# A Mamba block with a quantised FFN on one core: the chunk states as three split products

## The diff under test

The state product becomes a split pass. ScalarE writes `xw_hi` (each pair) and `b_hi` (each group), GpSimd writes `xw_lo`, VectorE `b_lo`. On TensorE the first half of z moves ahead of the states and the second half between the states and the product with C. VectorE's second `scores` moves ahead of the scan. GpSimd's loop over pairs is written out for a group, the squares are put into `zs` in one instruction, and SiLU of x moves behind the high part of slot 0. To make room, some buffers share memory.

```diff
+        b_hi = sb("b_hi", [P, NCH - 1, P], F32R)
+        b_lo = sb("b_lo", [P, NCH - 1, P], F32R)
...
+        xw = b_T[:, :].rearrange("p (c n) -> p c n", c=NCH)
+        xw_hi = sb("xw_hi", [P, NCH - 1, P], F32R)
+        xw_lo = sb("xw_lo", [P, NCH - 1, P], F32R)
...
-                for half in (1, 0):
-                    yh = ys[:, bass.ds(p * SEQ + half * HALF, HALF)]
-                    ins = eng.tensor_tensor(ysq[:, half * HALF:(half + 1) * HALF], yh, yh, ALU.mult)
-                ins.then_inc(y_squared, 1)
+                eng.tensor_tensor(zs[:, :], y, y, ALU.mult).then_inc(y_squared, 1)
...
+            def low_xw(q):
+                pool.wait_ge(xw_hi_ready, q + 1)
+                eng.tensor_tensor(xw_lo[:, :, :], xw[:, 0:NCH - 1, :], xw_hi[:, :, :].bitcast(F32), ALU.subtract).then_inc(xw_lo_ready, 1)
+
+            def group(g):
+                for p in range(PPG):
+                    if p > 0:
+                        sum_y(g, p - 1)
+                    low_xw(g * PPG + p)
+                    if p > 0:
+                        square_y(g, p - 1)
+                    if followed(g, p, 2):
+                        split_lo(1, slot_no(g, p) + 1)
+                    if followed(g, p):
+                        split_lo(0, slot_no(g, p) + 1)
+                sum_y(g, PPG - 1)
+                square_y(g, PPG - 1)
...
+            def keep_b_hi(n):
+                for half in range(2):
+                    cs = slice(half * CPB, min((half + 1) * CPB, NCH - 1))
+                    act.wait_ge(b_turned, n * 2 + half + 1)
+                    eng.activation(b_hi[:, cs, :], ps_t[:, half, :].rearrange("p (c n) -> p c n", c=CPB)[:, 0:cs.stop - cs.start, :],
+                                   ACT.Copy).then_inc(b_hi_ready, 1)
...
                 if followed(g, p):
                     tap(0)
+                act.wait_ge(xs_ready, q * 2 + 2)
+                eng.activation(xw_hi[:, :, :], xw[:, 0:NCH - 1, :], ACT.Copy).then_inc(xw_hi_ready, 1)
...
-                act.wait_ge(y_gated, START + q)
+                act.wait_ge(sq_added, START + q)
...
-                    if half == 0 and followed(g, p):
-                        silu(x_next, conv_no(g, p))
                 if followed(g, p):
                     split_hi(0, slot_no(g, p) + 1)
+                    silu(x_next, conv_no(g, p))
...
+                scores(1)
                 dve.wait_ge(yoff_done, START + q)
                 dve.wait_ge(states_ready, q * 2 + 1)
...
-                scores(1)
...
                 def new_states(chunks):
                     for c in chunks:
-                        ins = eng.matmul(fn[:, c * CH:(c + 1) * CH], b_nat[:, c, :], xw[:, c, :], start=True, stop=True)
+                        for n, (b, w) in enumerate(((b_hi, xw_hi), (b_hi, xw_lo), (b_lo, xw_hi))):
+                            ins = eng.matmul(fn[:, c * CH:(c + 1) * CH], b[:, c, :], w[:, c, :], start=(n == 0), stop=(n == 2))
                     ins.then_inc(states_ready, 1)
 
+                pe.wait_ge(xs_ready, q * 2 + 1)
+                project(ps_t, 0, slot_no(g, p), (0,))
                 pe.wait_ge(ffn_added, 8)
                 pe.wait_ge(yoff_scaled, START + q)
-                pe.wait_ge(xs_ready, q * 2 + 1)
+                pe.wait_ge(xw_lo_ready, q + 1)
                 new_states(range(CPB))
+                new_states(range(CPB, NCH - 1))
                 pe.wait_ge(xs_ready, q * 2 + 2)
-                new_states(range(CPB, NCH - 1))
-                project(ps_t, 0, slot_no(g, p), (0,))
+                project(ps_t, 0, slot_no(g, p), (1,))
 
                 pe.wait_ge(s_step, q * 13 + 13)
...
                 ins.then_inc(yoff_done, 1)
-                project(ps_t, 0, slot_no(g, p), (1,))
```

More of the change, by code:

```diff
@@ L64, in mamba_ffn_kernel @@
         xc = sb("xc", [P, 2, SEQ])
-        bg = sb("bg", [P, 2, SEQ])
         xT = [sb("xT0", [P, SEQ])[:, :], xc[:, 0, :]]
@@ L68, in mamba_ffn_kernel @@
         c_T = xc[:, 1, :]
-        b_nat = bg[:, 0, :].rearrange("p (c n) -> p c n", c=NCH)
-        g_T = bg[:, 1, :]
+        g_T = sb("g_T", [P, SEQ])
+        b_hi = sb("b_hi", [P, NCH - 1, P], F32R)
+        b_lo = sb("b_lo", [P, NCH - 1, P], F32R)
         vec = [sb(f"vec{s}", [P, VEC]) for s in range(2)]
@@ L75, in mamba_ffn_kernel @@
         yoff = sb("yoff", [P, SEQ])
-        ysq = sb("ysq", [P, SEQ])
         sqs = sb("sqs", [P, SEQ])
@@ L80, in mamba_ffn_kernel @@
         xs = sb("xs", [P, NCH, P])
-        xw = sb("xw", [P, NCH, P])
+        xw = b_T[:, :].rearrange("p (c n) -> p c n", c=NCH)
+        xw_hi = sb("xw_hi", [P, NCH - 1, P], F32R)
+        xw_lo = sb("xw_lo", [P, NCH - 1, P], F32R)
         st = sb("st", [P, NCH - 1, P])
@@ L95, in mamba_ffn_kernel @@
         rs = sb("rs", [P, 5, 8])
-        dpar = sb("dpar", [P, 2, PAIRS])
-        te, tu = (t[:, :, :].rearrange("p c n -> p (c n)") for t in (xs, xw))
+        dpar = ys[:, SEQ * PPG - 2 * PAIRS:].rearrange("p (k q) -> p k q", k=2)
+        te, tu = xs[:, :, :].rearrange("p c n -> p (c n)"), xc[:, 0, :]
+        rates = tu.rearrange("p (c n) -> p c n", c=NCH)
         tt = ys[:, 0:PAIRS * VEC]
@@ L103, in mamba_ffn_kernel @@
         ffn_w = [ys[:, 4224 + kt * HID:4224 + (kt + 1) * HID] for kt in range(KT)]
-        ffn_z = bg[:, :, :].rearrange("p t (k o) -> p (t k) o", o=HID)
-        ffn_s = xc[:, :, :].rearrange("p t (k o) -> p (t k) o", o=HID)
+        ffn_z = xc[:, :, :].rearrange("p t (k o) -> p (t k) o", o=HID)
+        ffn_s = [t.rearrange("p (k o) -> p k o", o=HID) for t in (g_T[:, :], ys[:, 4224 + KT * HID:4224 + KT * HID + SEQ])]
         ffn_inv = rows[:, :, :, :, :].rearrange("p b h c i -> p b (h c i)")
@@ L132, in mamba_ffn_kernel @@
         raw_scale_in, inv_ready, inv_out = sem("raw_scale_in"), sem("inv_ready"), sem("inv_out")
-        inv_in, zp_in, scale_in, ffn_in = sem("inv_in"), sem("zp_in"), sem("scale_in"), [sem(f"ffn_in{kt}") for kt in range(KT)]
+        inv_in, zp_in, scale_in, ffn_in = sem("inv_in"), sem("zp_in"), [sem(f"scale_in{t}") for t in range(2)], [sem(f"ffn_in{kt}") for kt in range(KT)]
         raw_in = [sem(f"raw_in{s}") for s in range(2)]
@@ L159, in mamba_ffn_kernel @@
         yoff_scaled, res_added = sem("yoff_scaled"), sem("res_added")
+        xw_hi_ready, xw_lo_ready, b_hi_ready = sem("xw_hi_ready"), sem("xw_lo_ready"), sem("b_hi_ready")
         y_summed, y_gated, y_squared, sq_added = sem("y_summed"), sem("y_gated"), sem("y_squared"), sem("sq_added")
@@ L213, in load_ffn, with load_scales @@
                 sp.dma_start(ffn_w[kt], w_ffn[kt * P:(kt + 1) * P, :]).then_inc(ffn_in[kt], 16)
-            def load_scales(dst, src, landed):
+            def load_scales(dst, src, landed, k0=0, kn=KT):
                 by_block = src.rearrange("(k j) o -> j k o", k=KT)
@@ L219, in load_scales @@
                     rows_j = slice(j * QUANT_GROUP, (j + 1) * QUANT_GROUP)
-                    sp.dma_start(dst[rows_j, :, :], by_block[j].unsqueeze(0).to_broadcast([QUANT_GROUP, KT, HID])).then_inc(landed, 16)
+                    sp.dma_start(dst[rows_j, :, :], by_block[j][k0:k0 + kn, :].unsqueeze(0).to_broadcast([QUANT_GROUP, kn, HID])).then_inc(landed, 16)
             load_scales(ffn_z, q_zp, zp_in)
@@ L230, in _ @@
             load_ffn(3)
-            load_scales(ffn_s, q_scale, scale_in)
+            for t in range(2):
+                load_scales(ffn_s[t], q_scale, scale_in[t], 2 * t, 2)
             load_cpar(0, 0)
@@ L237, in _ @@
             sp.dma_start(dpar[:, 1, :], norm_w).then_inc(par_in, 16)
-            sp.dma_start(ysq[:, 0:HID], b_ffn.to_broadcast([P, HID])).then_inc(bias_in, 16)
+            sp.dma_start(wo_raw[:, :], b_ffn.to_broadcast([P, HID])).then_inc(bias_in, 16)
             sp.wait_ge(dt_step, 10)
@@ L278, in pair @@
                 sp.wait_ge(wo_lo_ready, START + q)
+                sp.wait_ge(bias_added, 8)
                 sp.dma_start(wo_raw[:, :], w_out[bass.ds(q * P, P), :]).then_inc(wo_in, 16)
@@ L353, in rescale @@
                 pool.wait_ge(ffn_clip, kt + 1)
-                pool.wait_ge(scale_in, KT * 16)
-                eng.tensor_tensor(w, w, ffn_s[:, kt, :], ALU.mult).then_inc(ffn_deq, 1)
+                pool.wait_ge(scale_in[kt // 2], KT * 16)
+                eng.tensor_tensor(w, w, ffn_s[kt // 2][:, kt % 2, :], ALU.mult).then_inc(ffn_deq, 1)
             def ffn_low(kt):
@@ L378, in _ @@
             for i in range(8):
-                eng.tensor_tensor(acc[:, i, :], acc[:, i, :], ysq[:, 0:HID], ALU.add).then_inc(bias_added, 1)
+                eng.tensor_tensor(acc[:, i, :], acc[:, i, :], wo_raw[:, :], ALU.add).then_inc(bias_added, 1)
             pool.wait_ge(ffn_quant, 8)
@@ L384, in _, with sum_y @@
             split_lo(0, 2)
[L386 to L394, removed]
+            def sum_y(g, p):
+                q = g * PPG + p
                 pool.wait_ge(res_added, START + q + 2)
-                y_off = ys[:, bass.ds(p * SEQ + CH, SEQ - CH)]
+                y_off = ys[:, p * SEQ + CH:(p + 1) * SEQ]
```

(38 more changed lines are left out.)

## What the kernel has to compute

```python
zxbcdt = hidden_states @ in_proj_w.T
...
xs = x * dt[..., None]
...
decay_states = jnp.exp(A_cumsum[..., -1:] - A_cumsum)
states = jnp.einsum('bckhn,bhck,bckhd->bchdn', B, decay_states, xs)
...
Y_off = jnp.einsum('bckhn,bchdn,bhck->bckhd', C, states, state_decay)
y = (Y_diag + Y_off).reshape(b, l + pad, NH, HD) + D_res
...
y = y * jax.nn.silu(gate)
```

## Where the time went without the edit

| of the profiled execution | |
|---|---|
| its own time | 1645.6 us |
| span of the profile | 1643.9 us |
| TensorE matmul (PE) busy | 1608.6 us, 98% |
| TensorE weight load (PEld) busy | 1363.6 us, 83% |
| VectorE (DVE) busy | 1233.9 us, 75% |
| ScalarE (ACT) busy | 1001.5 us, 61% |
| GpSimd (POOL) busy | 801.4 us, 49% |
| TensorE's share of the chain that ended last | 92% |
| of it the state products, L1120 | 6% |
| granted TensorE clock, mean | 0.999 |

### Its profile

The page is one execution under the profiler, slowest core; times in us unless marked ns, Lnnn a source line. Parts: engine busy times, 40 slices in busy tenths (PEclk is TensorE's granted clock), DMA queues, the critical chain, the costliest instruction groups (busy, mean ns, idle before and its releaser), DMA issues.

```text
span 1643.9 us, 33148 instructions
## 1 busy us (share of the span) xinstructions
PE 1608.6 (98%) x9852; PEld 1363.6 (83%) x9852; DVE 1233.9 (75%) x2233; ACT 1001.5 (61%) x1973; POOL 801.4 (49%) x502
## 2 busy tenths in 40 slices
PE   4899999999999999999999999999999999999999
PEld 4688888888888888888888888888888888888887
DVE  6778874888758885588857888488874888658873
ACT  4467762777437773477636775367753777447762
POOL 4536660566405763076613676047650567306752
PEclk9999999999999999999999999999999999999999
DMA  7343421343304442044312442124330434203521
GB/s 190 92 119 104 125 57 35 90 119 99 82 12 105 109 103 61 22 121 114 84 48 59 105 121 58 48 69 132 104 85 0 110 101 118 61 19 103 130 60 52
DMA packets 95750, 140.85 MB, mean 86 GB/s; under 512 B 35696, under 2 KB 35824, under 8 KB 95600
## 3 DMA queue, kind: packets, MB, share of 16 engines
q1 hardware_dynamic: 95008, 139.94, 32.0%
q10 hardware_dynamic: 720, 0.62, 0.2%
HBM read 135.18 MB, written 5.34 MB: 85 GB/s over the span
## 4 chain that ended last, share of the span: by engine, by line
PE 92%; DVE 3%; DMA 1%; issue 1%; ACT 1%; POOL 0%; SPq 0%; DVEq 0%; ACTq 0%; POOLq 0%
PE ps L956 44%; PE ps L1179 19%; PE ps L1144 7%; PE ps L1133 6%; PE ps L1120 6%; PE ps L1102 4%; PE ps L1064 3%; DVE y_lo L903 1%; PE ps L1007 1%; PE ps L975 1%; DVE b_T L686 1%; PE ps L1163 1%; DMA rows<-inverse_scales 1%; DMA inverse_scales<-inv_raw 0%; PE ps L966 0%
## 5 line engine op out<-in xcount | busy, mean ns | idle before, releaser
L335 POOL TENSOR_TENSOR w_lo<-w_raw,w_hi 128x512 fp32r<-128x512 f32 x145 | 189.0, 1306 | 680.1 <-ACT w_hi L443 661.7
L956 PE MATMUL ps<-xn_hi,w_hi 128*128 128x512 f32 x1160 | 471.9, 407 | 2.8 <-POOL w_lo L335 2.8
L956 PE MATMUL ps<-xn_hi,w_lo 128*128 128x512 f32 x1160 | 453.9, 391 | 0.0
L956 PE MATMUL ps<-xn_lo,w_hi 128*128 128x512 f32 x1160 | 452.6, 390 | 0.0
L564 ACT ACTIVATE ps<-rows,vec 128x128 f32<-128x128 f32 x1024 | 308.9, 353 | 77.1 <-DVE ys L889 45.2
L956 PEld LDWEIGHTS ps<-xn_hi,w_lo 128*128 128x128 f32 x1160 | 218.1, 188 | 48.3
L956 PEld LDWEIGHTS ps<-xn_hi,w_hi 128*128 128x128 f32 x1160 | 218.7, 189 | 43.1 <-issue 4.4
L956 PEld LDWEIGHTS ps<-xn_lo,w_hi 128*128 128x128 f32 x1160 | 219.1, 189 | 39.2
L903 DVE TENSOR_TENSOR y_lo<-ys,y_hi 128x512 fp32r<-128x512 f32 x112 | 92.3, 830 | 146.1 <-ACT y_hi L613 146.1
L686 DVE SCALAR_TENSOR_TENSOR xc<-ps,cpar,xc 128x511 f32<-128x511 f32 (+2 forms) x234 | 174.8, 747 | 22.2 <-ACT xc L447 16.7
L613 ACT ACTIVATE y_hi<-ys 128x512 fp32r<-128x512 f32 x112 | 69.1, 629 | 192.8 <-PE ps L1179 192.1
(11 more groups left out here) (144 smaller groups left out, 2471.8 us busy)
## 6 DMA issues: line engine op xcount, KB each, us to landing
w_raw<-w_in_dram SPq DMA_DIRECT2D x143, 256.0 KB, 3.4
yoff<-exp_cumsum SPq DMA_DIRECT2D x128, 224.0 KB, 3.6
rows<-cumsum_rows SPq DMA_DIRECT2D x64, 256.0 KB, 3.7
wo_raw<-w_out_dram SPq DMA_DIRECT2D x64, 256.0 KB, 2.6
rows<-cumsum_rows SPq DMA_DIRECT2D x64, 192.0 KB, 3.9
rows<-cumsum_rows SPq DMA_DIRECT2D x64, 128.0 KB, 3.8
rows<-cumsum_rows SPq DMA_DIRECT2D x64, 64.0 KB, 4.0
pair_vectors<-ys SPq DMA_DIRECT2D x1, 2112.0 KB, 7.5
```

The source lines that it names most:

```text
L335: eng.tensor_tensor(w_lo[slot][:, :], w_raw[slot][:, :], w_hi[slot][:, :].bitcast(F32), ALU.subtract).then_inc(lo_ready[slot], 1)
L956: ins = eng.matmul(dst[:, h, :], w[slot][:, kt * P:(kt + 1) * P], a[:, kt, h * HALF:(h + 1) * HALF], start=(kt == 0 and n == 0), stop=(kt ...
```

## Timing with the edit

New time over old: 1.0338, so slower.

The change made the kernel slower: 1704.1 us, median of 4 runs (1703.59 to 1705.02), beside 1648.99 us before, median of 4. The ratio is 1.0338, with a 95% interval of 1.0323 to 1.0354, or 55.1 us more. The granted TensorE clock of the profiled execution is 0.998, beside 0.999 before, so the clock is not the reason.

The account below looks back on a forecast made before the run. The prediction took TensorE to set the pace. To the kernel before it added 42 to 50 us for the states' 21 instructions over 64 pairs and took 3 us back for type changes: 1692 us, range 1652 to 1706.

Parts of the forecast that it names:

- the price of the new products: State products on TensorE: 21 split instructions at 0.105 to 0.111 us, 0.65 to 0.78 us more per pair, 42 to 50 us.
- row sums: TensorE instructions moving one column against 128x128 weights, 0.105 us each, taken as evidence that the weight load sets the price.
- quicker load of split weights: Rival for the states: a split load takes about 0.064 us, 21 cost 1.34 us, time 1634 us; any faster outcome got 0.19.
- 0.22 us for 128 columns: Opposite rival for the states: 128 columns run at the f32 price per product, about 1849 us; chance one in ten.
- 3 us back from fewer type changes: TensorE, z, states and x now of one type: one or two type changes fall away, 0.05 us each.
- the splitting is off the path: GpSimd's subtraction, about 2.1 us per pair, and ScalarE's copy, about 1.1 us, are covered by z's first half on TensorE.
- the group ends change little: Ends of the groups of pairs: the change should alter little there; no size was given.

## Review

### Why the prediction was right in direction and 12 us short

**The main cause.** An instruction of the state products costs TensorE one load of 128 weight columns, 0.11 us, whether it is a pass of a plain f32 product or one of the three split products, and the 128 moving columns of a split product hide behind that load. Three split products need 21 loads for a pair's seven states where f32 needs 14. The states went from 1.56 to 2.29 us on a chain that is TensorE throughout. That is 47 us of the 55.1 us; 6.4 us more are idle time of TensorE at the group ends. With f32 products put back in the changed kernel, and all else left as changed, the loss fell from 55.1 to 8.5 us. With half of the weight columns in two of three products the states took 1.58 us, with half of the moving columns there 2.27 us.

The Trainium skill, page "TensorE: Matmul & The Clock Gate", section "LDWEIGHTS (loading the stationary operand)", gives the time of a load in ns as the weight's columns divided by 1.2, whatever the contraction size: an estimate of 107 ns for 128 columns. The trace agrees with 109 ns for a split product and 111 ns for an f32 pass.

**Right: the price of the new products.** The forecast took 0.105 us an instruction from row sums with a single moving column, or 0.111 us from the f32 states, 2.21 to 2.34 us a pair and 42 to 50 us in all. Measured were 2.29 us and 0.73 us more a pair, 47 us. The row sums were the sign to trust: an instruction that moves one column and still takes 0.105 us doesn't pay for columns. With 0.109 us an instruction, neither rival of the forecast showed: no quicker load of split weights (0.064 us), and no 0.22 us for 128 columns.

**Wrong: 3 us back from fewer type changes.** The forecast read the stretched first matmul of a projection as the price of going from f32 to split operands, and expected one or two of these to vanish, now that z, states and x are of one type. They gave nothing back. The timeline of the kernel after, where TensorE goes from split states to the second half of z, split too (start us, us, engine, line, what):

```profile
838.42 0.28 PE L1139 MATMUL ps<-xw_hi,b_lo 128*128 128x128 f32 x1
838.54 0.44 PE L974 MATMUL ps<-xn_hi,w_hi 128*128 128x512 f32 x1
838.82 0.39 PE L974 MATMUL ps<-xn_lo,w_hi 128*128 128x512 f32 x1
```

Both are split, and still 0.28 us pass between the first two matmuls of 512 columns, where later ones follow at 0.23 us. Between f32 and split it had been 0.32 us, but these twelve matmuls as a whole take 2.81 us behind split states and 2.78 us behind the f32 states put back into the changed kernel: the type in front makes them no quicker. The stretched first matmul was no price to begin with. In the kernel before, all three stretches of projections of a pair begin with one, and yet two of them took 5.47 us for 24 and 2.73 us for 12, 0.228 us a matmul. What makes the stretch, no run here shows. The projections took 0.05 us more a pair, 3 us lost where 3 us were to be gained: a miss of 6 us.

**Right for the pairs: the splitting is off the path.** GpSimd's new subtraction took 2.14 us a pair, ScalarE's new copy 0.94 us, and within the pairs of the kernel after TensorE never waited for them. A first half of z ahead of the states was cover enough.

**Wrong: the group ends change little.** The forecast put nothing down for them. TensorE sat idle for 0.9 us at each of seven group ends, 6.4 us in all. The new order moves VectorE's low part of the output weights next to a GpSimd subtraction. VectorE was held up there, taking 1.83 us instead of 0.74 us, and the product for which the next projection waits came late. With that product put ahead of the low part the wait was gone, and the kernel was 50.3 us over the one before instead of 55.1 us. The size of this loss is partly luck: with the order unchanged and half of the moving columns in two of three products, VectorE was held up at three of the seven ends, and TensorE waited at these alone, 2.7 us in all.

The two misses, some 6 us each, are what separates 1692 us from the measured 1704.1 us.

### What to carry to other kernels

Before a small f32 product is split into passes, count weight loads and not columns: a split in three turns two loads into three, and pays only where the moving side is long enough to hide them. At 512 columns it is here: three split products take 0.68 us, at 0.228 us each, and a plain f32 one took 0.86 us (at the kernel's start, two of them in 1.72 us). An instruction with as many weight columns and hardly any moving ones, in the same trace, gives the price of the load. When work moves between engines, look at which VectorE instructions now run beside GpSimd ones, above all at the few ends where an engine off the chain releases the one on it. Which of the two is held up can hang on 0.01 us.

### What the runs showed of the hardware

- The spacing of split products follows the weight columns: 0.11 us after 128, 0.05 to 0.07 us after 64, both with 128 moving columns. Cutting the moving columns to 64 in two of three products changed hardly anything (2.27 us for 21, against 2.29 us).
- VectorE and GpSimd can hold each other up. In the kernel after, the low part of the output weights on VectorE took 1.83 us instead of 0.74 us where it started with GpSimd's subtraction, in about every second pair; in the pairs between, where VectorE came 0.12 us first, it was GpSimd's subtraction that took 1.77 us instead of 1.29 us. An instruction that reads one input from PSUM was not held up: `yoff` took 1.09 us beside a GpSimd subtraction, where it was put ahead of the low part, and 1.08 us without one beside it. The Trainium skill, page "GPSIMD Engine Reference", section "Specifications", says that GpSimd shares its SBUF interfaces with VectorE and contends with VectorE instructions that have two SBUF inputs. The traces agree: the low part reads both its inputs from SBUF, and once it was moved away from the subtraction it averaged 743 ns, for 1229 ns in the kernel after.
